# Graph network kernel: edge arrays loaded in the first stage and kept, weight preparation moved to the second stage, overflow region filled from a zeroed tile

## The chip, the cores and the metric

The kernel runs on 1 core of a Trainium2 chip. Its time is the device time of one execution in microseconds (us). A core has five engines with an instruction queue each: TensorE (PE) multiplies matrices, VectorE (DVE), ScalarE (ACT) and GpSimd (POOL) compute elementwise, SyncE (SP) issues DMAs. ACT and POOL issue DMAs too. All DMAs of the core are carried by the same 16 DMA engines; what SP issues goes through the queue called q1 in the profile, what ACT issues through q10, what POOL issues through q0.

## The reference

Four graph layers over one graph of 50,000 nodes with 128 features and 25,000 edges sorted by destination; each layer's result is added to its input and normalised over the features:

```python
edge_index = jnp.stack([src, dst])
x = _layernorm(x + L0(x, edge_index, ...))                      # two mean-aggregating (SAGE) convolutions
x = _layernorm(x + L1(x, edge_index, edge_attr_10, ...))        # attention over edges, gated skip, FFN
x = _layernorm(x + L2(x, edge_index, edge_weight, ...))         # three degree-normalised convolutions
x = _layernorm(x + L3(x, edge_index, ...))                      # pooled mean, one product, relu
```

Every layer needs x[src] summed per dst. L1 also needs products of the weights that do not depend on the nodes (for the gate: Wskip times a column difference of Wbeta), L2 needs its batch-norm scales folded into its weights.

## The kernel before, in words

The 50,000 nodes are padded to 98 tiles of 512 (four blocks of 128). The 25,000 edges are padded to 25,088 and held as [128 partitions, 196]: partition p has the edges 196p to 196p+195, in five arrays of 98 KB (source, destination, weight, and the destinations of the previous and the next edge). Each block of 128 nodes takes the edges that end in it with one indirect DMA ("window") of up to 128 rows; blocks with more edges than that ("overflow") read a row made beforehand in the region rows 0 to B1 = 24,832 of the DRAM table `scratch_big`. Rows B1 on hold the nodes' features.

`build` (line 2645) runs the stages one after the other. A stage is a `Block`: every engine has its own program, and the stage ends when all five have come to their ends. `clear_semaphores` (line 2632) follows each stage, and the next one starts. So a stage lasts until its last engine is done, issuing of DMAs included. Work of one stage does not run in another, except DMAs that are in flight, on semaphores made in `build`.

`setup_phase` (line 80):
- SP issues the load of `dst_i`, then 21 loads of weights (line 148) and ten small ones (lines 152 to 160), then a store of zeros from `zrow` to the last 128 rows of `scratch_msga` (line 163), then waits for `split_ready`, issues three stores of the split biases (line 167), and waits for these to land.
- ACT issues two DRAM to DRAM copies: the input x into `scratch_big` rows B1 on (line 177, 25.7 MB), and the first B1 rows of x into the overflow region (line 178, 12.7 MB), which only has to hold finite numbers. Both count on `C.copied`, a semaphore that outlives the stage.
- POOL makes constants. DVE makes one-hot tables of the edges' tiles, and PE counts the edges of each block from them (lines 215 to 234).
- DVE then waits for all the weights (lines 235 and 236) and prepares them: scales folded in (lines 238 to 246), `dcol` and broadcasts (248 to 251), after two products on PE (275, 276) two copies (255, 256), and the biases split into three bf16 parts (259, 260).

`window_phase` (line 279): SP loads the five edge arrays (line 350). DVE waits for them (line 438), then runs one long chain: scans along the edges for degree and count, with small transposes on PE between them; selection tables (lines 510 to 512); then it waits for 34 products on PE (lines 400 to 407), and makes overflow metadata (lines 518 to 532). SP stores pointers to DRAM and reads them back in another shape (354, 356), the same for `ovmeta` (358, 360), stores the overflow rows' and the edges' metadata (363, 366), waits for these, and loads `ov_row` (371).

`sage1_phase` (line 544) starts with `sp.wait_ge(C.copied, ...)` and `pool.wait_ge(C.copied, ...)` (lines 604 and 624), then makes the overflow rows, then POOL issues its 392 window gathers (line 634). POOL's first instruction in it is that of line 1313.

`edge_phase` (line 973, after the two SAGE stages) computes attention scores per edge. SP loads the five edge arrays again and five arrays of weights (line 1044). DVE waits for all ten (line 1162), adds B1 to the source and destination numbers (1163, 1164), and POOL waits for that (line 1062) before its 392 gathers of node rows (line 1069).

Of the kernel before, what the change touches and what calls it, by code (L numbers as in the profile page):

```python
# [26 lines left out]
B2, B3 = B1 + NODES, B1 + 2 * NODES  # L27
BIG_ROWS = B1 + 4 * NODES
# [51 lines left out]
def setup_phase(nc, C, A):  # L80

    ctx = ExitStack()
    with ctx:
        def sb(name, shape, dt=F32):
            return ctx.enter_context(nc.sbuf_tensor("p0_" + name, shape, dt))
# [34 lines left out]

        loaded_dst, loaded_w, loaded_c = sem("loaded_dst"), sem("loaded_w"), sem("loaded_c")
# [3 lines left out]
        dcol_ready, split_ready = sem("dcol_ready"), sem("split_ready")  # L125
# [3 lines left out]
        zeroed = sem("zeroed")  # L129
        split_in = sem("split_in")  # L130
# [3 lines left out]
        def _(sp):  # L134
            sp.dma_start(dst_i[:, :], A.dst_cols).then_inc(loaded_dst, 16)

            for dst, src in (
                (C.w1l[:, :], A.W1lT), (C.w1r[:, :], A.W1rT), (C.w2l[:, :], A.W2lT), (C.w2r[:, :], A.W2rT),
                (C.wq[:, :], A.Wq), (C.wsk[:, :], A.Wskip), (wskT[:, :], A.WskipT),
# [8 lines left out]
                sp.dma_start(dst, src).then_inc(loaded_w, 16)  # L148
            C.n_w = 21
            for name, src in (("pool", A.pb), ("gcnl", A.gbl)):  # L150
                at = BROW[name][0]
                sp.dma_start(brow[:, at:at + D], src).then_inc(loaded_c, 16)
            sp.dma_start(gcols[:, 0, :], A.gb_cols).then_inc(loaded_c, 16)
            sp.dma_start(gcols[:, 1, :], A.gbe_cols).then_inc(loaded_c, 16)
            sp.dma_start(gcols[:, 2, :], A.gg_cols).then_inc(loaded_c, 16)
            sp.dma_start(gbc[:, 0, :], A.gg0.partition_broadcast(P)[:, 0, :]).then_inc(loaded_c, 16)
            sp.dma_start(gbc[:, 1, :], A.gg1.partition_broadcast(P)[:, 0, :]).then_inc(loaded_c, 16)
            sp.dma_start(wcols[:, 0:1], A.wbeta_b_col).then_inc(loaded_c, 16)
            sp.dma_start(wcols[:, 1:2], A.wbeta_c_col).then_inc(loaded_c, 16)
# [2631 lines left out]
```

## Time and profile before

| what | value |
|---|---|
| median of 3 runs | 5274.38 us (5266.58 to 5275.63) |
| the profiled execution | 5275.29 us |
| its span in the profile | 5273.4 us |
| mean granted TensorE clock | 0.873 |
| busy share of PE, DVE, POOL, ACT | 79%, 57%, 56%, 39% |
| setup stage, from the timeline | 0 to 100.7 us |
| window stage | 100.7 to 170.9 us |
| edge stage starts | 1217.65 us |

The span is the time between the first and the last instruction of the profiled execution; the 1.9 us by which the execution's own time is longer lie around it. Starts in the timeline are counted from the span's start.

### The profile page before, as it was taken

The numbers are of one execution on the slowest core, as the hardware profiler recorded it, in microseconds if no ns is written. First come the engines' busy times: TensorE is split into PE (matmuls) and PEld (weight loads), VectorE is DVE, ScalarE is ACT, GpSimd is POOL, SyncE is SP. The second block draws the span as 40 slices with busy tenths as digits, with TensorE's granted clock in tenths as the row PEclk, the third lists the DMA queues.
The fourth block names the chain that finished last, engine by engine and source line by source line (L and its number), as shares of the span: only waits on it lengthen the run. The fifth ranks groups of instructions, "written<-read, shape, count | busy, mean of one in ns | idle before, by whom it ended". The sixth has DMA issues, their size and how long they took to land. (4 is left out here: it accounts for less than half of the span.)

```text
span 5273.4 us, 69457 instructions
## 1 busy us (share of the span) xinstructions
PE 4147.8 (79%) x18116; PEld 2793.9 (53%) x18116; DVE 2981.9 (57%) x10134; ACT 2064.7 (39%) x5016; POOL 2970.3 (56%) x3074
## 2 busy tenths in 40 slices
PE   1467667676999399989999889999788856666776
PEld 1244434443555266644444467777688833334655
DVE  3343447772222599965555433332578779995666
ACT  0122224442111133345555545555222257673444
POOL 0477767776777033322222265554677767766776
PEclk9788889996777599999999989999899977776667
DMA  9377757772222465644444445554799967764555
GB/s 311 102 210 216 214 178 213 212 207 73 55 55 55 139 174 170 171 134 144 145 145 145 128 143 163 164 161 146 245 308 310 305 178 211 209 196 132 157 159 147
DMA packets 1145775, 913.72 MB, mean 173 GB/s; under 512 B 147282, under 2 KB 1005933, under 8 KB 1145386
## 3 DMA queue, kind: packets, MB, share of 16 engines
q1 hardware_dynamic: 1013465, 664.31, 42.5%
q0 software_dynamic: 94288, 206.16, 14.1%
q10 hardware_dynamic: 37632, 38.82, 2.4%
q8 instruction: 152, 2.49, 0.2%
q14 instruction: 238, 1.94, 0.1%
HBM read 585.47 MB, written 361.84 MB: 180 GB/s over the span
## 5 line engine op out<-in xcount | busy, mean ns | idle before, releaser
L1250 POOL DMA_INDIRECT ga_win<-scratch_big,c_idx x392 | 372.4, 950 | 247.9 <-issue 96.2
L1250 POOL DMA_INDIRECT gb_win<-scratch_big,c_idx x392 | 381.0, 972 | 126.4 <-issue 117.9
L634 POOL DMA_INDIRECT sa_win<-scratch_big,c_idx x392 | 372.5, 950 | 125.3 <-issue 116.5
L1250 POOL DMA_INDIRECT gc_win<-scratch_big,c_idx x392 | 371.5, 948 | 125.5 <-issue 114.0
L1250 POOL DMA_INDIRECT sb_win<-scratch_big,c_idx x392 | 370.6, 945 | 126.1 <-issue 118.9
L1250 POOL DMA_INDIRECT po_win<-scratch_big,c_idx x392 | 370.9, 946 | 125.4 <-issue 115.6
L2613 POOL TENSOR_TENSOR ff_small<-ff_small,ff_half_pow 128x4 f32<-128x4 f32 x98 | 98.7, 1007 | 540.0 <-DVE ff_small L2581 540.0
L1438 POOL TENSOR_TENSOR at_sumT<-at_outT,at_xT 128x512 f32<-128x512 f32 x98 | 151.4, 1545 | 418.4 <-DVE at_hT L1570 306.7
L1696 PE MATMUL ga_prow<-c_wg,ga_h1T 128*128 128x256 f32 x1568 | 354.6, 379 | 1.8 <-ACT ga_outb L1737 1.8
L1696 PEld LDWEIGHTS ga_prow<-c_wg,ga_h1T 128*128 128x128 f32 x1568 | 297.8, 190 | 84.3 <-issue 48.8
L1737 ACT ACTIVATE ga_outb<-ga_prow,c_dinv 128x256 f32<-128x256 f32 x392 | 153.5, 475 | 271.8 <-PE ga_prow L1696 271.8
L1903 ACT ACTIVATE gb_h2T<-gb_pturn_a,c_gb 128x512 f32<-128x512 f32 x98 | 67.3, 687 | 401.0 <-PE gb_pturn_a L1871 401.0
L1069 POOL DMA_INDIRECT es_gx<-scratch_big,es_gsrc x196 | 185.2, 945 | 65.7 <-issue 59.4
L1069 POOL DMA_INDIRECT es_gx<-scratch_big,es_gdst x196 | 185.0, 944 | 59.7 <-issue 59.7
L1768 DVE SCALAR_TENSOR_TENSOR ga_ag<-ga_xin,c_dinv,ga_pagg_a 128x128 f32<-128x128 f32 x196 | 55.0, 343 | 216.0 <-PE ga_pagg_a L1670 216.0
L2465 PE MATMUL ff_pdown_b<-ff_g,c_wf 128*128 128x512 f32 x392 | 176.3, 592 | 0.0
L2465 PE MATMUL ff_pdown_a<-ff_g,c_wf 128*128 128x512 f32 x392 | 176.3, 592 | 0.0
L1768 DVE SCALAR_TENSOR_TENSOR ga_ag<-ga_xin,c_dinv,ga_pagg_b 128x128 f32<-128x128 f32 x196 | 55.0, 343 | 212.8 <-PE ga_pagg_b L1670 212.8
L2499 ACT ACTIVATE ff_g<-ff_pup_a,c_bf 128x512 f32<-128x512 f32 x98 | 67.3, 687 | 254.9 <-PE ff_pup_a L2457 254.9
L2508 ACT ACTIVATE ff_xo<-ff_y,ff_small 128x128 f32<-128x128 f32 x392 | 160.3, 482 | 9.3 <-DVE ff_small L2587 9.3
L2294 ACT ACTIVATE po_xo<-po_y,po_shift,po_rstd 128x128 f32<-128x128 f32 x392 | 160.3, 482 | 1.3 <-DVE po_shift L2349 1.3
L2084 ACT ACTIVATE gc_xo<-gc_y,gc_shift,gc_rstd 128x128 f32<-128x128 f32 x392 | 159.8, 478 | 0.2 <-ACT gc_rstd L2075 0.2
(562 smaller groups left out, 11193.8 us busy)
## 6 DMA issues: line engine op xcount, KB each, us to landing
scratch_big<-ga_outb SPq DMA_DIRECT2D x98, 512.0 KB, 3.5
gb_rin<-scratch_big SPq DMA_DIRECT2D x98, 512.0 KB, 5.7
at_win<-scratch_msga SPq DMA_DIRECT2D x392, 68.5 KB, 1.9
scratch_big<-in_x ACTq DMA_DIRECT2D x1, 25088.0 KB, 95.5
sa_xT<-in_xT SPq DMA_DIRECT2D x98, 256.0 KB, 3.2
scratch_sT<-sa_hT SPq DMA_DIRECT2D x98, 256.0 KB
scratch_big<-sa_hrow SPq DMA_DIRECT2D x98, 256.0 KB
sb_hT<-scratch_sT SPq DMA_DIRECT2D x98, 256.0 KB, 3.7
```

Source lines behind the costliest of these rows:

```text
L634: pool.indirect_dma_start(out=win[:, k, b, :], out_offset=None, in_=C.big[0:B2, :], in_offset=bass.IndirectOffsetOnAxis(ap=C.idx[:, 0, at: ...
L1069: pool.indirect_dma_start(out=gx[:, n % GR, c, j, :], out_offset=None, in_=C.big[0:B2, :], in_offset=bass.IndirectOffsetOnAxis(ap=idx[:, a ...
L1250: pool.indirect_dma_start(out=win[:, k, b, :], out_offset=None, in_=table, in_offset=bass.IndirectOffsetOnAxis(ap=idx[:, at:at + 1], axis= ...
L1438: nc.gpsimd.tensor_tensor(sumT[:, q, :], outT[:, q, :], xT[:, q, :], ALU.add).then_inc(sum_ready, 1)
L1696: mm = T.matmul(pR[:, b, :], h1T[:, t % 2, c, b * P:(b + 1) * P], C.wg1[:, c, :], start=(c == 0), stop=(c == 1))
L1737: ins = S.activation(outb[:, k, b, :], pR[:, b, :], ACT.Copy, scale=C.dinv[:, NB * t + b:NB * t + b + 1])
L1768: ins = V.scalar_tensor_tensor(ag[:, q, b, :], xin[:, k, b, :], C.dinv[:, NB * t + b:NB * t + b + 1], pagg[q][:, b, :], ALU.mult, ALU.add)
L2084: ins = S.activation(xo[:, k, b, :], y[:, k, b, :], ACT.Identity, bias=shift[:, k, b:b + 1], scale=rstd[:, k, b:b + 1])
L2294: ins = S.activation(xo[:, k, b, :], y[:, k, b, :], ACT.Identity, bias=shift[:, k, b:b + 1], scale=rstd[:, k, b:b + 1])
L2465: mm = T.matmul(pd[t % 2][:, :], C.wf2[:, c, :], g[:, t % 2, c, :], start=(c == 0), stop=(c == FC - 1))
L2508: ins = S.activation(xo[:, k, b, :], y[:, k, b, :], ACT.Identity, bias=small[:, k, 3, b:b + 1], scale=small[:, k, 2, b:b + 1])
L2613: nc.gpsimd.tensor_tensor(small[:, k, 2, :], small[:, k, 0, :], half_pow[:, :], ALU.pow)\
```

## The change

1. The five edge arrays are loaded in `setup_phase`, right behind `dst_i`, into tiles that `build` keeps until the end of `edge_phase`. `window_phase` and `edge_phase` load them no more. B1 is added to source and destination in `window_phase`.
2. The zero store of `zrow` goes right behind the edge loads. The weights' loads follow, and nobody waits for them in `setup_phase`.
3. The weights' preparation with its two products, and the three bias stores, go to `window_phase`: on DVE between the selection tables and the wait for PE's products, on PE behind all else.
4. The overflow region is filled with zeros: POOL clears a tile `zfill` of [128, 776] fp32, and ACT's second DMA writes it 32 times for each partition, in place of the copy from x. It is still issued by ACT behind the first copy, after a wait for POOL.
5. The first and last waits: `edge_phase` waits only for its own five loads, and later on DVE; `window_phase` ends with SP's waits for the bias stores and the zero store.

```diff
 setup_phase
@@ sync
             sp.dma_start(dst_i[:, :], A.dst_cols).then_inc(loaded_dst, 16)
+            for to, of in (
+                (C.src_pm[:, :], A.src_pm), (C.dst_pm[:, :], A.dst_pm), (C.w_pm[:, :], A.w_pm),
+                (C.near_pm[:, 0, :], A.dst_prev_pm), (C.near_pm[:, 1, :], A.dst_next_pm),
+            ):
+                sp.dma_start(to, of).then_inc(C.edges_in, 16)
+            sp.wait_ge(made, 6)
+            sp.dma_start(C.msga[EDGES:EROWS, :], C.zrow[:, 0:D + HEADS + 1]).then_inc(C.zeroed, 16)
...
-            sp.wait_ge(made, 6)
-            sp.dma_start(C.msga[EDGES:EROWS, :], zrow[:, 0:D + HEADS + 1]).then_inc(zeroed, 16)
-
-            sp.wait_ge(split_ready, 1)
-            for n in range(3):
-                sp.dma_start(C.bias3[n:n + 1, :], bsplit[:, n, :]).then_inc(split_in, 16)
-            sp.wait_ge(split_in, 48)
-            sp.wait_ge(loaded_w, 16 * C.n_w)
-            sp.wait_ge(zeroed, 16)
@@ scalar
             act.dma_start(pieces(C.big[B1:B2, :]), pieces(A.x[0:NODES, :])).then_inc(C.copied, 16)
-            act.dma_start(pieces(C.big[0:B1, :]), pieces(A.x[0:B1, :])).then_inc(C.copied, 16)
+            act.wait_ge(made, 9)
+            act.dma_start(C.big[0:B1, :].rearrange("(p r) f -> p (r f)", p=P).rearrange("p (a c) -> p a c", a=ZA),
+                          C.zfill[:, :].unsqueeze(1).to_broadcast([P, ZA, B1 * D // P // ZA])).then_inc(C.copied, 16)
@@ gpsimd
             nc.gpsimd.memset(C.ones3[:, :], 1.0).then_inc(made, 1)
+            nc.gpsimd.memset(C.zfill[:, :], 0.0).then_inc(made, 1)
@@ vector, tensor: lines 235 to 261 and 274 to 276 taken out
 window_phase
@@ sync
-            for to, of in (
-                (src[:, :], A.src_pm), (dst[:, :], A.dst_pm), (w[:, :], A.w_pm),
-                (near[:, 0, :], A.dst_prev_pm), (near[:, 1, :], A.dst_next_pm),
-            ):
-                sp.dma_start(to, of).then_inc(loaded, 16)
...
             sp.dma_start(C.ptr[:, :], C.ptr_d[:, :].rearrange("(o t) b -> o (t b)", o=1)).then_inc(row_in, 16)
+            sp.wait_ge(split_ready, 1)
+            for n in range(3):
+                sp.dma_start(C.bias3[n:n + 1, :], C.bsplit[:, n, :]).then_inc(split_in, 16)
             sp.wait_ge(meta_ready, 1)
...
             sp.dma_start(C.ov_row[:, :], C.emeta[ds(first, P), :]).then_inc(C.ov_restored, 16)
+            sp.wait_ge(split_in, 48)
+            sp.wait_ge(C.zeroed, 16)
@@ tensor
             mm.then_inc(pe_made, 1)
+            pe.wait_ge(dcol_ready, 1)
+            T.matmul(pcarry[:, 0:1], C.wskT[:, :], C.dcol[:, 0:1], start=True, stop=True)
+            T.matmul(pcarry[:, 1:2], C.bskb[:, :], C.dcol[:, 0:1], start=True, stop=True).then_inc(pe_made, 1)
@@ vector
-            dve.wait_ge(loaded, 16 * 5)
+            dve.wait_ge(C.edges_in, 16 * 5)
...
             L(V.tensor_scalar(slope[:, :], pidx[0:2, :], -float(P), float(P), ALU.mult, ALU.add))
+            L(V.tensor_scalar(C.gsrc[:, :], src[:, :], B1, None, ALU.add))
+            L(V.tensor_scalar(C.gdst[:, :], dst[:, :], B1, None, ALU.add))
+            dve.wait_ge(C.loaded_c, 16 * 10)
+            dve.wait_ge(C.loaded_w, 16 * C.n_w)
+            inv = float((1.0 + EPS) ** -0.5)
+            L(V.scalar_tensor_tensor(C.gcols[:, 0, :], C.gcols[:, 2, :], inv, C.gcols[:, 0, :], ALU.mult, ALU.mult))
...
+            dve.sem_inc(dcol_ready, 1)
+            for n in range(3):
+                L(V.tensor_copy(C.bsplit[:, n, :], C.brow[:, :]))
+                L(V.tensor_tensor(C.brow[:, :], C.brow[:, :], C.bsplit[:, n, :], ALU.subtract))
+            dve.sem_inc(split_ready, 1)
             dve.wait_ge(pe_made, 2)
...
+            dve.wait_ge(pe_made, 4)
+            L(V.tensor_copy(C.gw[:, 1, :], pcarry[:, 0:1].to_broadcast([P, P])))
+            L(V.tensor_copy(C.cgate[:, :], pcarry[:, 1:2]))
 edge_phase
@@ sync
-                (src[:, :], A.src_pm), (dst[:, :], A.dst_pm),
-                (near[:, 0, :], A.dst_prev_pm), (near[:, 1, :], A.dst_next_pm), (w[:, :], A.w_pm),
                 (bq_bc[:, :], A.bq_row.partition_broadcast(P)[:, 0, :]),
@@ gpsimd
             nc.gpsimd.memset(ea[:, :, :], 1.0).then_inc(ones_made, 1)
-            pool.wait_ge(idx_made, 2)
@@ vector
-            dve.wait_ge(loaded, 16 * N_LOAD)
-            V.tensor_scalar(gsrc[:, :], src[:, :], B1, None, ALU.add).then_inc(idx_made, 1)
-            V.tensor_scalar(gdst[:, :], dst[:, :], B1, None, ALU.add).then_inc(idx_made, 1)
             c.link(V.tensor_tensor(cut[:, :, :], near[:, :, :], dst[:, :].unsqueeze(1).to_broadcast([P, 2, EB]),
                                    ALU.not_equal))
...
             dve.wait_ge(cut_chain, 9)
+            dve.wait_ge(loaded, 16 * N_LOAD)
```

## Rows read from the trace of the kernel before

**Rows 1.** POOL's groups by line: busy us, mean ns, idle before, releasers.
```profile
L634 POOL DMA_INDIRECT sa_win<-scratch_big,c_idx x392 | 372.5, 950 | 125.3 <-issue 116.5 <-SPq L1306 6.1 <-PE sa_pagg_a L650 1.5
...
L1069 POOL DMA_INDIRECT es_gx<-scratch_big,es_gsrc x196 | 185.2, 945 | 65.7 <-issue 59.4 <-DVE es_gdst L1164 6.3
```

**Rows 2.** Timeline of the setup stage: start us, length us, engine, line, operation.
```profile
0.72 0.75 ACTq L177 DMA_DIRECT2D scratch_big<-in_x  x1
...
1.50 77.98 ACTq L178 DMA_DIRECT2D scratch_big<-in_x  x1
...
55.71 1.19 SPq L163 DMA_DIRECT2D scratch_msga<-p_zrow  x1
80.27 0.16 DVE L238 SCALAR_TENSOR_TENSOR p_gcols<-p_gcols 128x4 f32<-128x4 f32 x1 [47.78 <-DMA p_wcols<-in_wbeta_a_col]
...
90.39 1.21 DVE L260 TENSOR_TENSOR p_brow<-p_brow,p_bsplit 1x1024 f32<-1x1024 f32 x1
91.69 1.89 SPq L167 DMA_DIRECT2D c_bias<-p_bsplit  x3
100.69 0.34 SPq L350 DMA_DIRECT2D wi_src<-in_src_pm  x1
```

**Rows 3.** Stretches of the start: busy us by engine, clock, DMA share, GB/s.
```profile
50.00:80.00 30.00, 0.00 (x0) 0.00 (x0) 0.00 (x0) 0.00 (x0) 0.00 (x0) 1.00 0.97 319
...
96.00:120.00 24.00, 0.00 (x0) 0.00 (x0) 1.37 (x9) 1.28 (x1) 0.66 (x4) 1.00 1.02 321
...
126.00:133.00 7.00, 1.29 (x5) 0.67 (x5) 5.34 (x18) 0.00 (x0) 0.00 (x0) 1.00 0.20 77
```

**Rows 4.** DMA issues by line: count, KB each, us from issue to landing.
```profile
scratch_big<-in_x ACTq DMA_DIRECT2D x1, 25088.0 KB, 95.5
...
scratch_big<-in_x ACTq DMA_DIRECT2D x1, 12416.0 KB, 131.5
...
wi_src<-in_src_pm SPq DMA_DIRECT2D x1, 98.0 KB, 7.9
...
wi_near<-in_dst_next_pm SPq DMA_DIRECT2D x1, 98.0 KB, 17.0
...
scratch_msga<-p_zrow SPq DMA_DIRECT2D x1, 68.5 KB, 26.3
```

**Rows 5.** Timeline of the window stage and the first instruction of sage1.
```profile
120.19 0.76 DVE L440 TENSOR_TENSOR wi_kp<-wi_near,wi_dst 128x196 f32<-128x196 int32 x2 [17.23 <-DMA wi_near<-in_dst_next_pm]
...
127.78 0.33 SPq L354 DMA_DIRECT2D scratch_ptr<-wi_ptr_i  x1
...
132.79 0.22 SPq L356 DMA_DIRECT2D c_ptr<-scratch_ptr  x1
...
159.80 0.61 DVE L518 SCALAR_TENSOR_TENSOR wi_meta_f<-c_iota,wi_slope,wi_pmisc 2x392 f32<-2x392 f32 x1 [12.95 <-PE wi_pov L407]
...
160.88 0.22 SPq L358 DMA_DIRECT2D scratch_ovmeta<-wi_meta_i  x1
...
162.05 0.21 SPq L360 DMA_DIRECT2D c_ovmeta<-scratch_ovmeta  x1
...
164.70 0.78 SPq L363 DMA_DIRECT2D scratch_emeta<-wi_ov_rows  x2
165.53 0.36 SPq L366 DMA_DIRECT2D scratch_emeta<-wi_rows  x1
169.74 0.40 SPq L371 DMA_DIRECT2D c_ov_row<-scratch_emeta  x1
170.90 0.19 POOL L1313 TENSOR_TENSOR c_gate_out<-c_gate 128x1 f32<-128x1 f32 x1 [69.52 <-POOLq L2635]
```

**Rows 6.** Timeline of the edge stage's start.
```profile
1217.65 0.94 POOL L1061 MEMSET es_ea<- 11x1024 f32 x1 [20.88 <-POOLq L2635]
...
1224.15 0.26 DVE L1163 TENSOR_SCALAR es_gsrc<-es_src 128x196 int32<-128x196 int32 x1 [11.49 <-DMA es_wekv<-in_Wev]
```

**Rows 7.** The page's DMA queues: packets, MB, share of 16 engines over the span.
```profile
q1 hardware_dynamic: 1013465, 664.31, 42.5%
```

More of the change, by code:

```diff
@@ L27 @@
 B2, B3 = B1 + NODES, B1 + 2 * NODES
+ZA = 32
 BIG_ROWS = B1 + 4 * NODES
@@ L292, in sem @@
             return C.sems[-1]
-        src, dst = sb("src", [P, EB], I32), sb("dst", [P, EB], I32)
-        w = sb("w", [P, EB])
-        near = sb("near", [P, 2, EB], I32)
+        src, dst, w, near = C.src_pm, C.dst_pm, C.w_pm, C.near_pm
         kp = sb("kp", [P, 2, 2, EB])
@@ L422, in _ @@
             V = nc.vector
-            chain = Chain(dve, chain_made, 99)
+            chain = Chain(dve, chain_made, 999)
             chain.begin(0)
@@ L990, in sem @@
             return C.sems[-1]
-        src, dst = sb("src", [P, EB], I32), sb("dst", [P, EB], I32)
-        gsrc, gdst = sb("gsrc", [P, EB], I32), sb("gdst", [P, EB], I32)
-        near = sb("near", [P, 2, EB], I32)
+        dst, near, w = C.dst_pm, C.near_pm, C.w_pm
         bq_bc = sb("bq_bc", [P, D])
@@ L1020, in edge_phase @@
         pq = [ps("pq_" + "ab"[q], [P, JT, D]) for q in range(2)]
-        loaded, ones_made, idx_made = sem("loaded"), sem("ones_made"), sem("idx_made")
+        loaded, ones_made = sem("loaded"), sem("ones_made")
         gathered = C.gathered["scores"]
@@ L1065, in _ @@
                     pool.wait_ge(x_ps, 2 * (n - GR + 1))
-                for c, idx in ((0, gsrc), (1, gdst)):
+                for c, idx in ((0, C.gsrc), (1, C.gdst)):
                     for j in range(JT):
@@ L2672, in build, with edge_part @@
         C.gstats = keep("gstats", [P, 6 * TILES])
+        edges = ctx.enter_context(ExitStack())
+        def edge_part(name, shape, dt=F32):
+            return edges.enter_context(nc.sbuf_tensor("c_" + name, shape, dt))
+        C.src_pm, C.dst_pm, C.gsrc, C.gdst = (edge_part(n, [P, EB], I32) for n in ("src_pm", "dst_pm", "gsrc", "gdst"))
+        C.near_pm, C.w_pm = edge_part("near_pm", [P, 2, EB], I32), edge_part("w_pm", [P, EB])
         early = ctx.enter_context(ExitStack())
@@ L2682, in build, with prepared @@
         C.upper = first_part("upper", [TILES, TILES])
+        C.zfill = first_part("zfill", [P, B1 * D // P // ZA])
+        prep = ctx.enter_context(ExitStack())
+        def prepared(name, shape, dt=F32):
+            return prep.enter_context(nc.sbuf_tensor("c_" + name, shape, dt))
+        C.zrow, C.brow, C.gcols = prepared("zrow", [P, HID]), prepared("brow", [1, BROWS]), prepared("gcols", [P, 3, 4])
+        C.bsplit, C.wcols, C.dcol = prepared("bsplit", [1, 3, BROWS], BF16), prepared("wcols", [P, 3]), prepared("dcol", [P, 2])
+        C.bskb, C.wskT, C.gbc = prepared("bskb", [P, P]), prepared("wskT", [P, D]), prepared("gbc", [P, 2, HID])
         def scratch(name, shape):
@@ L2701, in build @@
             lambda: window_phase(nc, C, A),
+            prep.close,
             lambda: sage1_phase(nc, C, A),
@@ L2705, in build @@
             lambda: edge_phase(nc, C, A),
+            edges.close,
             lambda: attn_phase(nc, C),
@@ L2720, in build @@
         C.ov_restored, C.n_restored = ctx.enter_context(nc.semaphore("ov_restored")), 0
+        C.edges_in, C.loaded_w, C.loaded_c, C.zeroed = (
+            ctx.enter_context(nc.semaphore(n)) for n in ("edges_in", "loaded_w", "loaded_c", "zeroed"))
         C.copied, C.n_copies = ctx.enter_context(nc.semaphore("copied")), 2
```

84 lines of the change are left out of this document (28 added, 56 removed).

## The prediction

> **What bounds the kernel now.** I read the busy shares first: no engine is full over the whole span, so the stages must be read one by one. The groups by line come next. In the first SAGE stage POOL issues 392 gathers of 950 ns; of the 125.3 us it is idle between them, 116.5 are its own issue gap, so about 488 us of that stage are paced by POOL and start with its first gather. In the edge stage the same holds: 392 gathers, and besides the issue gap a single wait, 6.3 us for `es_gdst` before the first one [rows 1]. Both stages start and end as a whole with POOL's first gather. The change touches neither's steady state, so it is worth what it takes from the time before that first gather, in three places: setup, window, edge start.
>
> *Setup (0 to 100.7 us).* DVE has nothing to do from 32.5 us on: it waits 47.8 us for the last small weight load, prepares the weights from 80.27 to 91.60, SP stores the biases, and the next stage starts at 100.69 [rows 2]. The weights are late because the 16 DMA engines are full: 0.97 busy at 319 GB/s from 50 to 80 us, 1.02 at 321 from 96 to 120 [rows 3]. What fills them is ACT's two copies, of 25,088 and 12,416 KB, landing 95.5 and 131.5 us after their issue, so at 96.2 and 133.0 us [rows 2, 4]. The row that matters most for the change is ACT's: its second issue occupied ACT from 1.50 to 79.48 us [rows 2]. A stage cannot end before ACT has left that instruction.
>
> *Window (100.7 to 170.9 us).* DVE waits 17.23 us for the edge arrays, then a single chain runs through DVE, PE and SP to the last store, and POOL opens the next stage at 170.90 [rows 5].
>
> **The sum, part by part.**
>
> *Setup without weight preparation.* DVE's and PE's own table work is over by 32.5 us. Two engines stay: SP and ACT. SP's last issue ended at 56.90 [rows 2]. Five edge loads now stand ahead of the weights. When the DMA engines were full these five took from 100.69 until DVE went on at 120.19, so 19.5 us [rows 2, 5]. Taking all of that as delay, SP is done issuing by 76.4 us. (Below, the delay is nothing, if the queue has room: 57 plus some 3 us of issues.) ACT waits for POOL's clearing of `zfill`: a memset of 1024 elements took 0.94 us [rows 6], so it is over by some 4 us and hidden in the 78 us for which the issue is held anyway. What holds it is the first copy, since ACT is let go at 79.48 while that copy has 17 us to run; the new second DMA stands at the same place, so I take 79.5 again. Behind the last engine's end the next stage begins in 0.8 us (170.14, where SP's issue ends, to 170.90) [rows 5]. Window start: **80.3 us** in place of 100.7, 20.4 us gained. Bounds: 77 (SP last, ACT let go early) and 82.
>
> *Window without load wait.* The arrays' landing, at the latest about 20 us into the run, is hidden by setup's 80 us: the 17.2 us wait goes. The chain from 100.7 to 170.9 is 70.2 us; without the wait it is 53.0, which would put sage1's start at 133.3.
>
> *Moved preparation.* It ran 11.3 us, from 80.27 to 91.60, PE's turn included [rows 2]; the two additions of B1 take 0.26 us each [rows 6]. Together 11.9 us. They stand where DVE was idle for 12.95 us until PE's products were done [rows 5]. They fit, with 1 us to spare, more because the two copies behind PE move to the end. Cost 0; without that cover it would be 11.9. Its data: the zero store landed at 82.0 (55.7 plus 26.3) [rows 2, 4], and weights ahead of it by then; plus at most 19.5 that is 101.5 us. DVE was done with the tables at 159.80 - 12.95 = 146.85; everything behind the load wait moves by 20.4 + 17.2 = 37.6, so it gets there at 109.2. Hidden, by 7.7 us. The three bias issues (1.89 us) lie on SP between the pointer reload and `meta_ready`: the split is ready at 109.2 + 11.9 = 121.1, the issues end at 123.0, `meta_ready` comes at 123.3; cost 0, at most 1 us. PE's two extra products and DVE's two copies run beside SP's last stores, which keep SP from 165.5 to 169.7: 0.
>
> *New collisions.* The window stage's small DMAs now run while the fill is still going. Before, the pointer store was answered after 5.0 us (127.78 to 132.79), in the tail of the copy; the `ovmeta` store, when DMA was idle, after 1.2 us (160.88 to 162.05) [rows 5]. In the new order `ovmeta` is stored at 160.88 - 37.6 = 123.3 us, with the fill running. At 5.0 us SP comes back at 128.3 where the overflow rows are ready at 127.1 (164.70 moved by 37.6): 1.2 us lost. The metadata stores are issued by 129.5 and need every DMA engine; at 126 to 133 us the engines were 0.20 busy [rows 3], so a few had copy work until 133.0. Before, SP was past its wait for these stores at 169.7, 3.8 us after the last issue; a load of 98 KB on full engines took 7.9 us to land [rows 4]. With the fill done at about 133 I take 135.5. From there to sage1's first instruction it was 1.2 us. Sage1's start: **136.7 us**, against 170.90: **34.2 us gained**. Ends: 133.3 (no collision) and 140 (7.9 us and more for the stores).
>
> *The fill itself* must land before sage1 may go on. Same bytes as before, 12.7 MB. The copy of that size took 133.0 - 96.2 = 36.8 us behind the first one. No row shows a store of this shape. Queue q1 moved 664.31 MB in 42.5% of 5273.4 us of 16 engines, 296 GB/s while busy [rows 7]; at that rate 12.7 MB take 43 us, landing at 139. At the copy's rate it is 133. I take 133, since its 3,104-byte pieces are nearer the copy's 4,096 than q1's mean of 655 bytes. Either way it delays sage1 by at most 3 us, as the window stage ends at the same time.
>
> The Trainium skill ("DMA: Bandwidth & Descriptors", section Bandwidth) measures 425 GB/s for a 16 MB load between HBM and SBUF on 128 partitions. By that figure the fill, an estimate, would take 30 us and land near 126, so that the stores met no traffic and sage1 began about 2 us earlier; the trace's 321 GB/s while the copies run stands against it, though these are DRAM to DRAM.
>
> *Edge stage.* POOL's memset ends at 1218.59; with `idx_made` gone the first gather follows at the issue gap of 0.3 us. It was at 1224.9 (1218.59 + 6.3 of wait). **6.0 us gained** [rows 1, 6], all of it, since POOL paces the stage. The remaining five loads land before the first tile's products need them, which is at least eight gathers of 1.25 us later.
>
> Sum: 34.2 + 6.0 = 40.2 us. Against the profiled execution's 5275.3 that is 5235.1; the median lies 0.9 below it: **5234 us**. About 0.2%, or 10.5 us, is what a measurement here can tell from no change; the three runs lie 9 us apart.
>
> **The rivals.**
>
> A. *ACT is not held.* If the fill's issue is taken at once, setup ends with SP, at 60 to 76 us, and the window stage would be done at 113 to 130. Then the fill's landing at about 126 to 133 is the last thing, and sage1 starts at about 130: 5228. For it: the first copy was let go in 0.75 us. Against: the second was held for 78 [rows 2]. Chance 0.10.
>
> B. *Collisions cost more.* The pointer store has the weights' backlog before it in the same queue, the bounces take 8 rather than 5 us, the weights come at 110 and not 101, or the fill, at a rate below q1's mean, lands at 142 or later. Each brings sage1's start to about 143 to 155, a gain of 22 to 34 in all: 5241 to 5253. The 26.3 us of the zero store speaks for it, that all of q1 is empty from about 101 on against it. Chance 0.17.
>
> C. *Slower.* The fill becomes the bound. It reads the same 776 numbers of a partition 32 times and is spread by partitions. Sage1 must start after 170.9 + 6.0 + 10.5 = 187.4 for the kernel to be slower by over 0.2%; the fill, begun at 96.2, would take over 91 us, under 140 GB/s. On a quarter of the engines it would: at 20 GB/s each (321 over 16), 80 GB/s, 159 us, landing at 255 us and 5353 us in all. Nothing in the rows shows a store so slow. Chance 0.03.
>
> The Trainium skill (same page, section Rules for kernel authors) says that a leading zero-stride broadcast of few copies confines a DMA to as many engines, and advises 128 partitions outermost. Here the broadcast is second and the partitions are outermost on both sides, so by that rule the mechanism of C does not arise; no run shows it yet.
>
> D. *No effect*, if copies keep the stage as long and only waits move: the gain under 10 us. It would need the window stage to grow by 30 us. Chance 0.02.
>
> Forecast 0.68. Faster: forecast, A and B, 0.95; same 0.02; slower 0.03. The forecast's own range is 5229 to 5240; A and B and the 9 us between runs widen it to **5224 to 5252**.
>
> **What the new profile would show.** ACT's second issue ends near 79.5 and the first DVE instruction of the window stage stands at 80 to 81. No wait before line 440's successor. DVE's prep lies between the tables and `wi_meta_f`, whose wait shrinks from 12.95 to 1 to 3 us. The `ovmeta` bounce takes 2 to 5 us. The fill lands between 125 and 140, sage1 starts at 134 to 140. The edge stage's first gather follows the memset by 0.3 us. I am wrong in the first step if window starts before 76 or after 84; in the collisions if sage1 starts past 142; in the size of the gain if any later stage changes by more than 3 us.

## The result, and the profile after

| what | before | after |
|---|---|---|
| median, the two kernels on one chip | 5270.48 us (5264.49 to 5275.63, 4 runs) | 5222.55 us (5215.84 to 5223.83, 4 runs) |
| ratio, 95% interval | | 0.9907 (0.989 to 0.9924) |
| profiled execution / its span | 5275.29 / 5273.4 us | 5223.83 / 5222.0 us |
| window stage starts | 100.7 us | 73.4 us |
| sage1 starts (POOL's first instruction) | 170.9 us | 128.8 us |
| edge stage starts, to its first gather | 7.2 us | 1.1 us |

The gain is 47.9 us, where 40.2 were forecast. The median lies 1.5 us under the range. Of the 11.5 us between it and the forecast, 3.9 are the base (5270.48 here, against the 5274.38 that the forecast started from) and 7.6 the gain itself. Taken from the forecast's own base the same gain would give 5226.5, inside the range: it took both to fall out of it.

Timeline of the setup stage after the change, up to the first instruction of the window stage (the lines answer to [rows 2]):

```profile
0.72 0.76 ACTq L162 DMA_DIRECT2D scratch_big<-in_x  x1
...
3.52 0.44 SPq L128 DMA_DIRECT2D c_near_pm<-in_dst_next_pm  x1
3.64 68.78 ACTq L164 DMA_DIRECT2D scratch_big<-c_zfill  x1
...
64.37 1.18 SPq L155 DMA_DIRECT2D c_wcols<-in_wbeta_a_col  x1
...
73.47 0.17 DVE L387 TENSOR_SCALAR wi_R<-c_cnt 98x4 f32<-98x4 f32 x1 [40.45 <-PEq L2614]
```

ACT's second issue is still what ends the stage, as forecast, but it ends at 72.4, not at 79.5. SP has left its last issue at 65.5 and DVE its tables at 33.0 (73.47 less 40.45 of idle time), so neither holds the stage up.

DMA issues after, with the time from issue to landing in the last column (as in [rows 4]):

```profile
scratch_big<-in_x ACTq DMA_DIRECT2D x1, 25088.0 KB, 91.5
scratch_big<-c_zfill ACTq DMA_DIRECT2D x1, 12416.0 KB, 120.5
...
c_near_pm<-in_dst_next_pm SPq DMA_DIRECT2D x1, 98.0 KB, 15.4
```

The copy lands at 92.2 (0.7 + 91.5), the fill at 124.1 (3.6 + 120.5), 31.9 us behind it. Before, it was 96.2 and 133.0 [rows 2, 4]. The windows say the same; the two stretches from 96 us on are the fill (columns as in [rows 3]; last: clock, DMA share, GB/s):

```profile
50.00:70.00 20.00, 0.00 (x0) 0.00 (x0) 0.00 (x0) 0.00 (x0) 0.00 (x0) 1.00 1.00 335
96.00:110.00 14.00, 8.44 (x18) 4.70 (x19) 12.76 (x30) 0.00 (x0) 0.00 (x0) 1.00 1.03 396
110.00:120.00 10.00, 7.95 (x37) 4.69 (x35) 6.83 (x18) 0.00 (x0) 0.00 (x0) 0.83 0.99 382
```

Timeline of the window stage up to sage1 (answers to [rows 5]):

```profile
75.28 0.76 DVE L400 TENSOR_TENSOR wi_kp<-c_near_pm,c_dst_pm 128x196 f32<-128x196 int32 x2
...
82.87 0.34 SPq L306 DMA_DIRECT2D scratch_ptr<-wi_ptr_i  x1
...
91.73 0.24 SPq L308 DMA_DIRECT2D c_ptr<-scratch_ptr  x1
...
102.56 0.16 DVE L482 SCALAR_TENSOR_TENSOR c_gcols<-c_gcols 128x4 f32<-128x4 f32 x1
...
111.14 1.21 DVE L499 TENSOR_TENSOR c_brow<-c_brow,c_bsplit 1x1024 f32<-1x1024 f32 x1
...
114.93 0.61 DVE L502 SCALAR_TENSOR_TENSOR wi_meta_f<-c_iota,wi_slope,wi_pmisc 2x392 f32<-2x392 f32 x1 [2.58 <-PE wi_pov L364]
...
116.01 0.24 SPq L313 DMA_DIRECT2D scratch_ovmeta<-wi_meta_i  x1
...
119.77 0.22 SPq L315 DMA_DIRECT2D c_ovmeta<-scratch_ovmeta  x1
...
120.03 0.79 SPq L318 DMA_DIRECT2D scratch_emeta<-wi_ov_rows  x2
120.86 0.36 SPq L321 DMA_DIRECT2D scratch_emeta<-wi_rows  x1
127.19 0.39 SPq L326 DMA_DIRECT2D c_ov_row<-scratch_emeta  x1
128.77 0.19 POOL L1292 TENSOR_TENSOR c_gate_out<-c_gate 128x1 f32<-128x1 f32 x1 [54.68 <-POOLq L2614]
```

L400 has no wait (17.23 us before). The preparation runs from 102.56 to 112.35 inside what was DVE's idle time, and the wait for PE behind it is 2.58 us in place of 12.95. The `ovmeta` round trip takes 3.8 us. The metadata stores, issued by 121.2, are answered at 127.19, 6.0 us later, where it was 3.8 us without other traffic [rows 5]; the fill landed in between, at 124.1. The stage lasts 55.3 us (73.4 to 128.8).

The edge stage's start (answers to [rows 6]), and POOL's group of gathers by source in it, which had the wait before (to [rows 1]):

```profile
1177.61 0.94 POOL L1043 MEMSET es_ea<- 11x1024 f32 x1 [22.42 <-POOLq L2614]
...
1178.71 0.94 POOL L1050 DMA_INDIRECT es_gx<-scratch_big,c_gsrc  x1 [0.16 <-issue]
```

```profile
L1050 POOL DMA_INDIRECT es_gx<-scratch_big,c_gsrc x196 | 185.4, 946 | 59.6 <-issue 59.6
```

The wait for `es_gdst` is gone and nothing stands in its place: 6.1 us.

**Where the rest of the trace's difference lies.** The spans differ by 51.4 us: 42.1 by sage1's start, 6.1 by the edge stage's start, 8.7 between the edge stage's last gather and the first scan over the edges (28.6 us before, 19.9 after; "the tail" below), less 5.5 given back over the other stages in pieces of up to 3, which no run explains. The 8.7 are no work of the change. Windows of that tail (same columns, PE's busy time first) show PE's clock. Before:

```profile
1717.00:1742.00 25.00, 22.55 (x52) 11.85 (x50) 4.34 (x8) 3.60 (x5) 0.00 (x0) 0.50 0.00 1
```

After:

```profile
1668.00:1687.00 19.00, 15.44 (x59) 9.27 (x57) 6.00 (x9) 3.67 (x5) 0.25 (x1) 0.82 0.02 6
```

And the changed kernel once more, in the repetition after_timed below:

```profile
1669.00:1696.00 27.00, 24.96 (x68) 14.54 (x68) 6.08 (x9) 4.27 (x6) 0.45 (x1) 0.56 0.02 5
```

The granted clock is 0.50 (1.2 GHz all the time) in the first, 0.82 (mostly 2.4) in the second, and 0.56 in the third, of the same kernel as the second: there the tail takes 27.7 us. So this piece comes and goes between executions. The two starts alone give 42.1 + 6.1 = 48.2 us, and the medians give 47.9; that they agree so well is in part chance, since the whole trace without the 8.7 us gives 42.7.

### The profile page after: what moved, and what is told of

The parts are those of the page before. It is cut to its first block and busy times, and to the rows that moved or that the text cites. A ratio compares the mean times of both kernels' runs of the same rounds, so it can differ in the third digit from the quotient of the medians.

```text
span 5222.0 us, 69477 instructions
## 1 busy us (share of the span) xinstructions
PE 4151.1 (79%) x18116; PEld 2796.4 (54%) x18116; DVE 2979.5 (57%) x10134; ACT 2067.6 (40%) x5016; POOL 2975.4 (57%) x3075
## 5 line engine op out<-in xcount | busy, mean ns | idle before, releaser
L1229 POOL DMA_INDIRECT gb_win<-scratch_big,c_idx x392 | 382.1, 975 | 128.3 <-issue 119.6
L621 POOL DMA_INDIRECT sa_win<-scratch_big,c_idx x392 | 372.4, 950 | 127.1 <-issue 115.9
L1229 POOL DMA_INDIRECT gc_win<-scratch_big,c_idx x392 | 372.2, 950 | 125.9 <-issue 117.1
L1229 POOL DMA_INDIRECT sb_win<-scratch_big,c_idx x392 | 371.9, 949 | 125.9 <-issue 117.0
L1229 POOL DMA_INDIRECT po_win<-scratch_big,c_idx x392 | 371.7, 948 | 125.2 <-issue 113.3
L1050 POOL DMA_INDIRECT es_gx<-scratch_big,c_gsrc x196 | 185.4, 946 | 59.6 <-issue 59.6
L1050 POOL DMA_INDIRECT es_gx<-scratch_big,c_gdst x196 | 185.0, 944 | 59.7 <-issue 59.7
## 6 DMA issues: line engine op xcount, KB each, us to landing
scratch_big<-in_x ACTq DMA_DIRECT2D x1, 25088.0 KB, 91.5
```

The source lines that it names most:

```text
L621: pool.indirect_dma_start(out=win[:, k, b, :], out_offset=None, in_=C.big[0:B2, :], in_offset=bass.IndirectOffsetOnAxis(ap=C.idx[:, 0, at: ...
L1050: pool.indirect_dma_start(out=gx[:, n % GR, c, j, :], out_offset=None, in_=C.big[0:B2, :], in_offset=bass.IndirectOffsetOnAxis(ap=idx[:, a ...
L1229: pool.indirect_dma_start(out=win[:, k, b, :], out_offset=None, in_=table, in_offset=bass.IndirectOffsetOnAxis(ap=idx[:, at:at + 1], axis= ...
```

## The experiments

Each kernel is the changed one with the edit shown, but for fill_only, which is the kernel before with one part of the change. Three marks are read from each trace: start of the window stage, first instruction of sage1, and first gather of sage1. Kernels with one execution (u_copy, fill_only, u_prep, u_edges, late_fill) are read by these marks, since single times scatter: the changed kernel's five in after_timed lie 11 us apart, and the nine of before beside them 21. The marks scatter too: in three traces of the changed kernel sage1 starts at 128.8, 128.3 and 132.1. A difference to 128.8 is therefore known to some 4 us. "Sage1 starts" is POOL's first instruction in it, which stands behind POOL's wait for ACT's two transfers.

| kernel | time, us | window starts | sage1 starts | its first gather |
|---|---|---|---|---|
| before | 5270.48 | 100.7 | 170.9 | 187.9 |
| after | 5222.55 | 73.4 | 128.8 | 145.7 |
| after_again | 5224.33, one run | 75.0 | 128.3 | 145.1 |
| after_timed | 5218.68, 5 runs | 78.7 | 132.1 | 148.8 |
| u_copy | 5227.28, one run | 77.0 | 138.1 | 154.8 |
| fill_only | 5252.66, one run | 97.2 | 159.5 | 176.5 |
| u_prep | 5238.24, one run | 98.0 | 150.5 | 167.5 |
| u_edges | 5237.90, one run | 76.0 | 141.5 | 158.5 |
| fill_first | 5219.77, 4 runs | 41.5 | 127.8 | 140.5 |
| pool_w_fill_first | 5215.83, 4 runs | 35.1 | 127.9 | 140.6 |
| late_fill | 5207.45, one run | 64.5 | 125.2 | 141.2 |
| late_fill_timed | 5210.03, 4 runs | 66.7 | 126.0 | 142.3 |

**The changed kernel repeated.** No edit.

> The changed kernel once more, to see which of its differences come again. In the changed kernel's first trace ACT was held in its second issue until 72.4 us, against 79.5 before, and the last two tiles of the edge stage were multiplied at twice the speed, which was worth 8.6 us. Theory K (the kind and the order of the transfers set ACT's release): 72 to 73 us again, the window stage starts at 73 to 74, sage1 at 128 to 130. Rival R (it varies from run to run): release anywhere from 72 to 80. For the end of the edge stage I expect that it may fall either way, since the clock is granted by what PE did before: the time from the last gather's issue to the first at_hT is either about 112 or about 120 us.

> The changed kernel again, as it is, beside the next one on the same chip. Theory: about 5222 us, as before; window stage from 73 to 75 us, first transfer landed at 91 to 92, fill at 123 to 125, sage1 from 128 to 129, first gather of that stage at 145 to 146. Rival (the gain of the runs so far was partly one chip's luck): a median above 5228.

Measured: 5224.33 us (one run; before beside it 5270.56), and 5218.68 us (5216.35 to 5227.57) against 5264.89 (5258.71 to 5279.62, 9 runs), ratio 0.9913 (0.9899 to 0.9926). The gain holds: 46.2 us here. But ACT's second issue ended at 72.4, 73.9 and 77.7 us in the three traces, so the window stage's start varies by 5.3 us for one and the same kernel: theory K (72 to 73 again) failed and rival R stands. The edge stage's tail took 20.0 us in after_again and 27.7 in after_timed. The trace of after_timed is of the slowest of its five runs, and all its marks miss the expectation, but its median meets it: window stage from 78.7, copy landed at 95.1, fill at 127.1, sage1 from 132.1, first gather at 148.8. What doesn't vary is the fill: 31.9, 31.8 and 32.0 us between the two landings.

Timeline of after_timed:

```profile
3.64 74.05 ACTq L164 DMA_DIRECT2D scratch_big<-c_zfill  x1
...
126.28 0.36 SPq L321 DMA_DIRECT2D scratch_emeta<-wi_rows  x1
...
130.48 0.39 SPq L326 DMA_DIRECT2D c_ov_row<-scratch_emeta  x1
...
132.07 0.19 POOL L1292 TENSOR_TENSOR c_gate_out<-c_gate 128x1 f32<-128x1 f32 x1 [52.71 <-POOLq L2614]
```

Here the stores go out at 126.6, as the fill's last part lands, and are answered in 3.8 us, as without traffic. The window stage lasts 53.4 us (53.3 in after_again), against 55.3 in the first trace.

**u_copy: the fill is undone, the rest stays.**

```diff
-            act.dma_start(C.big[0:B1, :].rearrange(...), C.zfill[:, :].unsqueeze(1).to_broadcast(...)).then_inc(C.copied, 16)
+            act.dma_start(pieces(C.big[0:B1, :]), pieces(A.x[0:B1, :])).then_inc(C.copied, 16)
```

> The changed kernel with the overflow region copied from x again in place of the fill (part 4 undone). Theory K1, the kind of the second transfer lets ACT go early: with the copy the release is back at about 79.5 us, the window starts at 80.3, the transfer lands at about 133, sage1 starts at 136 to 138, some 8 us later than with the fill. Theory K2, the order of SP's loads did it: release stays at 72 to 73, window start 73.4, but the transfer lands at 132 to 134, and then sage1 starts at about 134, held by it. Rival R: the release is not tied to either and varies.

Timeline of u_copy, ACT's second issue and the end of the window stage:

```profile
3.64 72.29 ACTq L164 DMA_DIRECT2D scratch_big<-in_x  x1
...
119.91 0.24 SPq L312 DMA_DIRECT2D scratch_ovmeta<-wi_meta_i  x1
...
125.47 0.22 SPq L314 DMA_DIRECT2D c_ovmeta<-scratch_ovmeta  x1
...
126.69 0.35 SPq L320 DMA_DIRECT2D scratch_emeta<-wi_rows  x1
136.46 0.39 SPq L325 DMA_DIRECT2D c_ov_row<-scratch_emeta  x1
138.05 0.19 POOL L1291 TENSOR_TENSOR c_gate_out<-c_gate 128x1 f32<-128x1 f32 x1 [60.45 <-POOLq L2613]
```

And its second transfer among the DMA issues, 132.0 us from issue to landing:

```profile
scratch_big<-in_x ACTq DMA_DIRECT2D x1, 12416.0 KB, 132.0
```

The first copy landed at 97.0, the second at 135.6, 38.6 us later. The stores, issued by 127.0, are answered at 136.5, just behind the copy. That is the picture which the forecast drew for the fill, with 133 and 136.7; it holds for the copy. ACT was let go at 75.9, which neither K1 (79.5) nor K2 (72 to 73) had: rival R again. Sage1's start is about where K1 had it (136 to 138), but by the copy's landing and not by a late window stage. The fill is worth 9.3 us at sage1's start (138.1 against 128.8; 6.0 against the latest of the three). The single time, 5227.28, is only 3 to 5 us above the changed kernel's and by itself would not show it.

**fill_only: the kernel before, and only the fill in place of the copy.**

```diff
-            act.dma_start(pieces(C.big[0:B1, :]), pieces(A.x[0:B1, :])).then_inc(C.copied, 16)
+            act.wait_ge(made, 9)
+            act.dma_start(C.big[0:B1, :].rearrange(...), C.zfill ...).then_inc(C.copied, 16)
@@ gpsimd
+            nc.gpsimd.memset(C.zfill[:, :], 0.0).then_inc(made, 1)
```

> The kernel before with the fill in place of its second copy, all else as before (part 4 alone). K1: ACT is released at 72 to 73 us but nobody gains by it, since DVE waits for the weights until about 80; the fill lands near 124, so the edge loads, issued at about 100, still meet full engines and cost 12 to 17 us. K2: release at 79.5. Both: sage1 starts at 165 to 171, so part 4 alone is worth 0 to 6 us.

Timeline of fill_only:

```profile
3.64 72.35 ACTq L180 DMA_DIRECT2D scratch_big<-c_zfill  x1
...
78.38 0.16 DVE L242 SCALAR_TENSOR_TENSOR p_gcols<-p_gcols 128x4 f32<-128x4 f32 x1 [45.36 <-DMA p_wcols<-in_wbeta_a_col]
...
109.33 0.76 DVE L444 TENSOR_TENSOR wi_kp<-wi_near,wi_dst 128x196 f32<-128x196 int32 x2 [9.90 <-DMA wi_near<-in_dst_next_pm]
```

The fill by itself gains 11.4 us at sage1's start (170.9 to 159.5), where 0 to 6 were expected: 3.5 at the window's start, and 7.3 since the wait for the edge arrays is 9.9 us and not 17.23 (12 to 17 expected). ACT was let go at 76.0, between K1 and K2. It landed at 124.0, and the transfer in front of it at 90.9. The edge stage keeps its wait, 5.8 us.

**u_prep: the weights' preparation goes back to setup** (DVE's instructions, their two waits; the bias stores and PE's products stay in the window stage).

```diff
@@ setup, vector: behind the tables
+            dve.wait_ge(C.loaded_c, 16 * 10)
+            dve.wait_ge(C.loaded_w, 16 * C.n_w)
+            L(V.scalar_tensor_tensor(C.gcols[:, 0, :], ...))
...
+                L(V.tensor_tensor(C.brow[:, :], C.brow[:, :], C.bsplit[:, n, :], ALU.subtract))
@@ window, vector: the same lines taken out
```

> The changed kernel with DVE's preparation of the weights and the split of the biases back in the setup stage, behind the wait for all weights; the two products stay in the window stage. My reckoning: the weights have landed by about 90 us (SP issues the last at 65.6 and the small ones took 22 to 26 us to land), the preparation without its two products takes 10 us, so the window starts at about 101, and sage1 at 101 + 53 = 154 to 156: 26 us later than with the whole change. If hiding the preparation behind PE were all that counted, it would be only 10 us later (139).

Timeline of u_prep:

```profile
87.43 0.16 DVE L226 SCALAR_TENSOR_TENSOR c_gcols<-c_gcols 128x4 f32<-128x4 f32 x1 [54.41 <-DMA c_wcols<-in_wbeta_a_col]
...
98.01 0.17 DVE L407 TENSOR_SCALAR wi_R<-c_cnt 98x4 f32<-98x4 f32 x1 [0.90 <-PEq L2614]
...
139.00 0.61 DVE L502 SCALAR_TENSOR_TENSOR wi_meta_f<-c_iota,wi_slope,wi_pmisc 2x392 f32<-2x392 f32 x1 [11.92 <-PE wi_pov L384]
```

The weights now come at 87.4, with five loads ahead of them (80.3 before); the window starts at 98.0 and sage1 at 150.5, 21.8 us later than in the changed kernel. That is 3.5 to 5.5 us less than expected, 3 of them at the window's start, but far from the 10 us that hiding the preparation alone would give: most of it is the wait for the weights. DVE waits 11.92 us for PE again. The window stage, free of transfers at its end, takes 52.5 us, against 53.0 in the forecast and 55.3, 53.3 and 53.4 in the three traces of the changed kernel: by this the collisions cost 2.8, 0.8 and 0.9 us (forecast 3.4).

**u_edges: the five edge loads go back to the window stage**, and are still kept for the edge stage.

```diff
@@ setup, sync
-            for to, of in ((C.src_pm[:, :], A.src_pm), ...):
-                sp.dma_start(to, of).then_inc(C.edges_in, 16)
@@ window, sync, first
+            for to, of in ((C.src_pm[:, :], A.src_pm), ...):
+                sp.dma_start(to, of).then_inc(C.edges_in, 16)
```

> The changed kernel with the five edge arrays loaded at the start of the window stage again (and kept for the edge stage). SP's issues end at 57 to 62 us, ACT is released at 73 to 76, the window starts at 74 to 77. DVE waits for the arrays, behind what is left of the weights in the same queue: 17 us as before the change, up to 30 with the backlog. Sage1 starts at 128.8 + 17 to 30 + 1, so 146 to 160; if the loads were hidden anyway (rival) it stays at 129 to 132.

Timeline of u_edges:

```profile
90.66 0.76 DVE L400 TENSOR_TENSOR wi_kp<-c_near_pm,c_dst_pm 128x196 f32<-128x196 int32 x2 [12.92 <-DMA c_near_pm<-in_dst_next_pm]
```

The wait is back with 12.92 us, and sage1 starts 12.7 us later (141.5). Both lie below the expectation (17 to 30, and 146 to 160), and the rival, 129 to 132, is out. Removing this wait is worth less beside the fill than the 17.2 us that it cost before. ACT's second issue ended at 74.9, within the spread of the changed kernel.

**fill_first: ACT issues the smaller transfer first.** This asks what holds ACT.

```diff
-            act.dma_start(pieces(C.big[B1:B2, :]), pieces(A.x[0:NODES, :])).then_inc(C.copied, 16)
             act.wait_ge(made, 9)
             act.dma_start(C.big[0:B1, :].rearrange(...), C.zfill ...).then_inc(C.copied, 16)
+            act.dma_start(pieces(C.big[B1:B2, :]), pieces(A.x[0:NODES, :])).then_inc(C.copied, 16)
```

> The changed kernel with ACT's two transfers in the other order: the zero fill (12.4 MB) first, the copy of x (25.1 MB) second, both still issued by ACT in the setup stage. Theory H (ACT is held until the transfer before has been handed out to the DMA engines but for some 17 to 20 us of it): ACT is free at 3.6 + 32 to 40 - 18, so at 15 to 25 us; the setup stage then ends with SP's last issue at 65.6 and the window starts at 66 to 67. Rival H2 (ACT is held for the work that is left in both): release near 72 as before. The transfers together land at 122 to 126 either way, since their bytes are the same; so with H the window stage is done at about 120, sage1 waits for them and starts at 123 to 126, 3 to 5 us earlier than in the changed kernel. Total 5216 to 5222.

Timeline of fill_first:

```profile
3.78 0.70 ACTq L163 DMA_DIRECT2D scratch_big<-c_zfill  x1
...
4.51 26.68 ACTq L165 DMA_DIRECT2D scratch_big<-in_x  x1
...
41.53 0.17 DVE L387 TENSOR_SCALAR wi_R<-c_cnt 98x4 f32<-98x4 f32 x1 [8.68 <-PEq L2614]
...
127.78 0.20 POOL L1292 TENSOR_TENSOR c_gate_out<-c_gate 128x1 f32<-128x1 f32 x1 [85.61 <-DMA scratch_big<-in_x]
```

Its windows, first with the fill running, then with the copy:

```profile
5.00:40.00 35.00, 17.92 (x198) 17.26 (x198) 24.07 (x22) 0.00 (x0) 0.00 (x0) 1.00 1.04 399
45.00:127.00 82.00, 17.18 (x62) 9.09 (x62) 35.69 (x92) 0.37 (x1) 0.00 (x0) 0.76 0.99 316
```

The hold follows the transfer in front: 26.7 us behind 12.7 MB, 68.8 to 78.0 behind 25.7 MB. So H2 is out; H had the kind right but not the size, as ACT is free at 31.2 and not at 15 to 25 (the fill landed at 43.6). The rates belong to the transfers and not to the time at which they run: 399 GB/s with the fill, 316 with the copy. The window stage starts 32 us earlier, since SP's last issue, too, now ends at 40.8 and not at 65.5. Sage1 opens at about 106 (SP issues its first loads there, L528, at 106.75) and then waits some 21 us for the copy, which lands at 127.7; the 85.61 us in the line above are POOL's idle time since its last instruction in the window stage. The first gather comes at 140.5, 12.7 us behind POOL's first instruction and not 17, since the stage's first loads are done by then. Sage1's start misses its expectation of 123 to 126. The median is 5219.77 us (5214.3 to 5222.87) against 5268.07, ratio 0.9907 (0.9891 to 0.9924): the same ratio as the changed kernel's.

**pool_w_fill_first: fill first, and POOL issues the 31 weight loads in SP's place.**

```diff
@@ setup: the loops over the weights and the small loads, word for word
-                sp.dma_start(dst, src).then_inc(C.loaded_w, 16)
+                pool.dma_start(dst, src).then_inc(C.loaded_w, 16)
```

> As fill_first, and the 31 weight loads are issued by POOL in the setup stage in place of SP. Nothing but the DMA engines is then long in setup: DVE is done at 33 us, POOL issues 31 loads at about 1 us each until 35 to 45 us. If the stage's end is set by its last issuer, the window starts at 36 to 46, and the window's work is over at 90 to 100. The two transfers still land at 122 to 126, so sage1 starts at 123 to 126: no better than fill_first, within 2 us, if the landing of the copies is what sets it now. If sage1 starts earlier, the landing is not the floor that I take it for. Against it: late weights or a slow POOL queue would show in the wait for the weights.

Measured: window stage from 35.1, both transfers landed at 127.8, sage1 at 127.9, first gather at 140.6; median 5215.83 us (5213.2 to 5224.33), ratio 0.9901 (0.9884 to 0.9918), not told apart from fill_first. The setup stage again ends with ACT, let go at 34.0 after 29.7 us. 38 us off the setup stage bring sage1's start 0.9 us once the 38 MB of the two transfers are the last thing.

**late_fill: ACT issues the fill as its first instruction of the window stage.**

```diff
@@ setup, scalar
-            act.wait_ge(made, 9)
-            act.dma_start(C.big[0:B1, :].rearrange(...), C.zfill ...).then_inc(C.copied, 16)
@@ window, scalar, first
+            act.dma_start(C.big[0:B1, :].rearrange(...), C.zfill ...).then_inc(C.copied, 16)
```

> The changed kernel with the fill issued by ACT at the start of the window stage, ahead of its wait for deg. Theory H: setup ends with SP at 65.6, window start 66 to 67; ACT is then held in the window stage until 72 to 74, which costs nothing as its root is wanted 17 us after the start (83); fill lands at 122 to 126, sage1 starts at 123 to 126. Rival: ACT's hold delays the root or the fill lands later, and sage1 is at 128 or later as with the change.

> ACT issues the fill as its first instruction of the window stage and no longer in setup. One look gave 5207, but sage1's first gather came only 4 us earlier than in the changed kernel (141.2 against 145.7). Theory (landing of the two transfers at 124 to 128 is now the floor, and the other 11 us of that look were differences of the later stages that come and go): sage1's first gather at 141 to 142, a median of 5217 to 5220, 2 to 5 us below the changed kernel beside it. Rival (the later order of transfers really helps the later stages): a median below 5212, with more than 6 us of the gain behind sage1's first gather in the trace, at the same mark as in the first look (from the end of the edge stage to the first gather of the graph convolutions).

Timeline of late_fill_timed:

```profile
64.70 1.25 SPq L155 DMA_DIRECT2D c_wcols<-in_wbeta_a_col  x1
66.69 6.87 ACTq L374 DMA_DIRECT2D scratch_big<-c_zfill  x1
...
123.78 0.39 SPq L323 DMA_DIRECT2D c_ov_row<-scratch_emeta  x1
125.98 0.19 POOL L1291 TENSOR_TENSOR c_gate_out<-c_gate 128x1 f32<-128x1 f32 x1 [58.62 <-DMA scratch_big<-c_zfill]
```

Setup now ends with SP's last issue. The fill's issue is still held, for 6.9 us, but in a stage in which ACT has nothing to do until 84 us. It is let go at 73.6 (71.8 in late_fill), 17 to 18 us before the copy in front lands: about where it was let go when issued 63 us sooner. The chain of the window stage and the landing of the fill (66.7 + 59.2 = 125.9) end together. The time is 5207.45 us in the one execution of late_fill, whose sage1, at 125.2, starts where theory H had it, and 5210.03 us (5207.54 to 5216.18) in late_fill_timed; the changed kernel beside it had 5218.68 (5216.35 to 5227.57), so the five and the four executions don't overlap. Ratio to before: 0.9899 (0.9884 to 0.9914). It is quicker than the changed kernel by 8.7 us in the medians, which is more than the theory's 2 to 5. In the two traces sage1's first gather comes 6.5 us earlier; late_fill and the first trace of the changed kernel differ by 4.5. The other 2 to 4 us are open: behind that gather late_fill gained most up to the first gather of the graph convolutions (5.6 us), late_fill_timed didn't gain there but in the edge tail's clock (8.4 us). So neither sentence of the expectation stands whole. Nor do the marks explain why this kernel should be the quickest: fill_first has its first gather sooner still (140.5), and the interval of its ratio, 0.9891 to 0.9924, overlaps this one.

## Why the prediction was right or wrong

- **Setup ends with ACT at 79.5, window start 80.3, bounds 77 and 82: this step failed.** The mechanism held: the second issue is held by the transfer in front (fill_first, late_fill_timed), and it alone ends the stage (with it gone from setup in late_fill_timed, the window starts at 66.7). The size of the hold was taken from one execution and the band around it was too narrow: 78.0 us before, 68.8, 70.3 and 74.1 in the changed kernel, so window starts of 73.4, 75.0 and 78.7. The first is also past the forecast's own sign that this step is wrong (before 76). In that trace it is 6.9 of the 7.9 us by which sage1 came earlier than forecast (128.8 for 136.7); in after_timed it is 1.6 of 4.6. fill_only and u_copy, each with one of the two parts, were let go at 76.0 and 75.9. As one kernel scatters by 5.3 us, these don't tell which part let ACT go sooner, and with one trace of the kernel before it isn't known how much that one scatters. Why ACT goes sooner stays open; the copy in front also landed sooner, at 92.2 and not 96.2.
- **The fill at the copy's rate: this term was mis-sized.** 36.8 us were taken and 31.9 measured, with 31.8 and 32.0 in the repetitions; and the transfer in front, for which the forecast kept 96.2, lands at 90.7 to 95.1 in the six traces with the fill behind it in setup, at 96.2 and 97.0 in the two with the copy. The fill lands at 124.1 and not at 133: 4.9 us by its own time and 4.0 by the one in front. The forecast gave the rate at most 3 us, because the window stage was to end no earlier. With the stage early it decides: u_copy's window opened at 77.0 and its sage1 still not before 138.1. Neither of the two errors would have brought sage1 to 128.8 alone. The Trainium skill ("DMA: Bandwidth & Descriptors", section Bandwidth) has 425 GB/s for a 16 MB load between HBM and SBUF, from which the forecast worked out a landing near 126 and set it aside for the trace's 321. The measured 398 GB/s (12.7 MB in 31.9 us; 396 and 382 in the windows) is nearer to the page than to the row, which was of a DRAM to DRAM copy.
- **Load wait gone, 17.2 us: right** for the kernel before. Undone in the changed kernel it is 12.9 us, as the fill also makes the loads faster.
- **Preparation hidden: right.** DVE's wait shrank to 2.58 us (forecast 1 to 3) and the weights were there. Undone, it costs 21.8 us at sage1's start, most of it waiting for the weights.
- **Collisions, 3.4 us: about right in the first trace (2.8), by luck.** They came to 0.8 and 0.9 in the two others, where the stores went out later against the fill. The forecast's stores, issued by 129.5, would have met a fill that had landed by 127.1 at the latest; its 3.4 us needed a fill that runs to 133. In the first trace the `ovmeta` round trip took 3.8 us for 5.0. The pointer round trip, which I had let pass at its old 5.0 us, took 8.9 (82.87 to 91.73); DVE was at the selection tables and nobody waited for it. The stores were answered at 127.2, 3.1 us behind the fill's landing (forecast: 2.5 behind).
- **Edge stage, 6.0 us: right** (6.1).
- **Rivals.** A (ACT not held, sage1 at about 130, 5228 us) gave nearly the right start of sage1 for a wrong reason: ACT is held, 68.8 us. B did not come: one of its conditions did, the pointer round trip of 8.9 us, but nobody waited for it. C did not come either: the fill ran on all engines (DMA share 1.03 and 0.99). By the Trainium skill's rule on leading zero-stride broadcasts (same page, section Rules for kernel authors) this layout should not be confined, and the trace agrees.
- **Signs.** The forecast called itself wrong in the size of the gain if a later stage changed by more than 3 us. The edge stage's tail did, by 8.7 us, but with PE's clock: two traces of the changed kernel differ there by 7.8 us (19.9 and 27.7).

The single undoings add up to 21.8 + 12.7 + 9.3 = 43.8 us at sage1's start, against 42.1 for the whole change there. Taken against each of the changed kernel's three traces, the sum runs from 34 to 45 us and the whole from 38.8 to 42.6, so no large overlap of the three parts shows, and more than that these runs can't tell.

## What to carry to other kernels

A stage ends when its last engine has left its last DMA issue, and an issue behind a large transfer on the same queue can hold its engine for tens of microseconds: put the second large transfer where its engine is idle anyway (here the next stage: 8.7 us in the medians, of which 4.5 to 6.5 are seen at the first gather). Price a transfer by rows of its own kind, store or copy, and give a number that comes from one trace the spread of several. When waits at the front are removed one by one, ask at each step where the next floor is; here it is the landing of 38 MB at 124 to 128 us, and 38 us less of setup then start the next stage's work 1 us sooner. A term that fits in one trace, as the collisions did here, may fit by luck: read it in a second trace.

## What the runs showed that was not expected

- The hold of an issue grows with the transfer in front of it: 26.7 and 29.7 us behind 12.7 MB, 68.8 to 78.0 behind 25.7 MB when issued at the start, 6.9 and 7.3 when issued at 64 to 67 us. It ended 12 to 21 us before that transfer landed, in all twelve traces.
- The fill doesn't end on all DMA engines at once. In after_timed it landed at 127.1, but the engines' busy share falls from 116 us on (last two columns: DMA share, GB/s):

```profile
116.00:118.00 2.00, 2.00 (x7) 0.79 (x6) 1.61 (x2) 0.00 (x0) 0.00 (x0) 1.00 0.72 276
...
120.00:122.00 2.00, 0.85 (x7) 0.50 (x6) 1.24 (x4) 0.00 (x0) 0.00 (x0) 1.00 0.16 54
```

- Writing one tile 32 times to DRAM moved 382 to 399 GB/s with the rest of the traffic while the engines were full (DMA share 0.99 and more), the large copy from DRAM to DRAM 316 to 335. Over a stretch that takes in the fill's end it was less: 360 at a share of 0.93 from 92 to 124 us in late_fill_timed.
- The last load of the edge arrays, 98 KB, took 2.2 us when issued at 3.1 us with ACT's first transfer coming only at 3.8 (fill_first), and 15.4 us when that transfer had been issued at 0.7 (after).
- The edge stage's tail took 18.5 to 20.8 us in seven of the twelve traces, 25.6 to 28.6 us in four and 22.2 in one. Where the clock was read, it was 0.82 in a short one (2.4 GHz for the most part) and 0.50 and 0.56 in two long ones (1.2 GHz all or most of the time); the changed kernel showed both. That is up to 9 us in a difference of two traces that the change has no part in.
